# The expert feed-forward of a one-layer image and text model: two matmuls run as one stream, the second two tiles behind the first

## The diff under test

- TensorE issues block f + 2 of the first matmul, then block f of the second one, for all three groups of 128 tokens (`LEAD = 2`), across the borders of tiles and batches. The three outputs of a tile add up side by side. `h_hi`, `h_lo` and `gel` shrink from 8 to 4 blocks.
- ScalarE evaluates Gelu twice per block, once with the rounded output `h_hi` and once in full as `gel`; VectorE only subtracts. The rounding copies on ScalarE and VectorE are gone.
- ScalarE makes `x2s` (now in `res`, which holds three tiles), not VectorE.
- The raw weights and both split weights exist twice; the batch loop goes by pairs of batches, so that the set is a constant. `w1_lo`, `w2_lo` and `h_lo` lie at the same addresses as `w1_raw`, `w2_raw` and `gel`.
- Normalization: (y - mean) * gamma, then times the inverse deviation plus (z + beta), two operations on VectorE, spread between the `h_lo` of the next tile; the result goes into `Z`, from which it is stored. GpSimd's last addition is gone.

```diff
-NHA = 3
+NH = 4
+LEAD = 2
...
+        raw = ExitStack()
+        gel = sb("gel", [P, NH, CW], F32, raw)
+        w1_raw = sb("w1_raw", [P, 2 * TOPK, DH, F], F32, raw)
+        w2_raw = sb("w2_raw", [P, 2 * TOPK, FQ, D], F32, raw)
+        raw.close()
+        h_lo = sb("h_lo", [P, NH, CW], F32R, ff)
+        w1_lo = sb("w1_lo", [P, 2 * TOPK, DH, F], F32R, ff)
         w2_lo = sb("w2_lo", [P, 2 * TOPK, FQ, D], F32R, ff)
...
 # ScalarE
+            def make_x2s(b, c, j):
+                t = b * NT + c * TC + j
+                r = nrows(c, j)
+                wait_apart(act, out_ready, t - TC + 1)
+                act.activation(res[0:r, c, j, :], z_at(t, r), ACT.Identity, bias=nmr2[0:r, bass.ds(t, 1)],
+                               scale=rstd2[0:r, bass.ds(t, 1)]).then_inc(x2s_ready, 1)
...
                 for f in range(NF):
                     act.wait_ge(f_ready, n + f + 1)
-                    act.wait_ge(h_lod, n + f + 1)
-                    act.activation(gel[:, f % 4, 0:w], ps[:, f % 4, 0:w], ACT.Gelu,
+                    act.activation(h_hi[:, f % NH, 0:w], ps[:, f % 4, 0:w], ACT.Gelu, bias=b1_cur[:, f:f + 1])
+                    act.activation(gel[:, f % NH, 0:w], ps[:, f % 4, 0:w], ACT.Gelu,
                                    bias=b1_cur[:, f:f + 1]).then_inc(gelu_done, 1)
-                    if f < NHA:
-                        act.wait_ge(gelu_done, n + f + 1)
-                        act.activation(h_hi[:, f, 0:w], gel[:, f % 4, 0:w], ACT.Copy).then_inc(h_hid_act, 1)
-                    if c == 1 and f == 1 and has_next:
-                        split_w2(b + 1)
+                    if nx and f < TC:
+                        make_x2s(*nx[:2], f)
+                    if nx and f == 4:
+                        split_xf(*nx[:2], 0)
+                    if nx and f == 6:
+                        split_xf(*nx[:2], 1)
+                    if has_next and c == 1 and f in (5, 7):
+                        split_w1(b + 1, 1 - p, (f - 5) // 2)
+                    if has_next and c == 2 and f in (3, 5):
+                        split_w2(b + 1, 1 - p, (f - 3) // 2)
...
# VectorE, the part of a tile; nx is the next tile, nx2 the one after it
+                if nx:
+                    low_h(*nx[:2], 0)
+                for j in range(TC):
+                    add_y(b, c, j)
+                if nx:
+                    low_h(*nx[:2], 1)
+                for j in range(TC):
+                    stats3(b, c, j)
+                if nx:
+                    low_h(*nx[:2], 2)
+                for j in range(TC):
+                    aggr3(b, c, j)
...
+                scale3(b, c, 0)
+                if nx:
+                    low_h(*nx[:2], 3)
+                scale3(b, c, 1)
+                scale3(b, c, 2)
+                if c == 1 and has_next:
+                    low_w2(b + 1, 1 - p, 0)
+                if nx:
+                    low_h(*nx[:2], 4)
+                if nx2:
+                    low_xf(*nx2[:2], 0)
+                finish3(b, c, 0)
+                if nx:
+                    low_h(*nx[:2], 5)
+                finish3(b, c, 1)
+                if c == 0 and has_next:
+                    low_w1(b + 1, 1 - p, 0)
...
+                if nx:
+                    low_h(*nx[:2], 6)
+                if nx2:
+                    low_xf(*nx2[:2], 1)
+                finish3(b, c, 2)
...
# TensorE
+            def second(b, c, p, f):
+                t = b * NT + c * TC
+                k, q = f // FQ, f % FQ
+                pe.wait_ge(h_lod, NF * (b * NC + c) + f + 1)
+                if c == 0 and q == 0:
+                    pe.wait_ge(w2_lod, TOPK * b + k + 1)
+                for j in range(TC):
+                    r = nrows(c, j)
+                    if f == 0:
+                        pe.wait_ge(y_done, t + j + 1)
+                    for i, (H, W) in enumerate(((h_hi, w2_hi), (h_hi, w2_lo), (h_lo, w2_hi))):
+                        ins = pe.matmul(ps[0:r, Y0 + j, 0:D], H[:, f % NH, j * P:j * P + r],
+                                        w_at(W, p, k)[:, q * D:(q + 1) * D],
+                                        start=(f == 0 and i == 0), stop=(f == NF - 1 and i == 2))
+                    if f == NF - 1:
+                        ins.then_inc(y_ready, 1)
...
+            def ffn(b, c, p, has_next):
+                nx = after(b, c, p, has_next, 1)
                 for f in range(NF):
+                    if f + LEAD < NF:
+                        first(b, c, p, f + LEAD)
+                    elif nx:
+                        first(*nx, f + LEAD - NF)
+                    second(b, c, p, f)
+                    if nx and f in (2, 4):
+                        if f == 4:
+                            pe.wait_ge(xf_lod, DH * (b * NC + c + 1) + 1)
+                        turn_x2(*nx[:2], f // 2 - 1)
```

More of the change, by code:

```diff
@@ L139, in build @@
         ff = ExitStack()
-        x2s = sb("x2s", [P, TC, D], F32, ff)
-        xf_hi = sb("xf_hi", [P, DH, CW], F32R, ff)
-        xf_lo = sb("xf_lo", [P, DH, CW], F32R, ff)
+        res = sb("res", [P, NC, TC, D], F32, ff)
+        xf_hi = sb("xf_hi", [P, NC, DH, CW], F32R, ff)
+        xf_lo = sb("xf_lo", [P, NC, DH, CW], F32R, ff)
         small = sb("small", [NB, 16, NE], F32, ff)
@@ L148, in build @@
         beta_row = sb("beta_row", [P, D], F32, ff)
[L149 to L152, removed]
+        h_hi = sb("h_hi", [P, NH, CW], F32R, ff)
+        w1_hi = sb("w1_hi", [P, 2 * TOPK, DH, F], F32R, ff)
         w2_hi = sb("w2_hi", [P, 2 * TOPK, FQ, D], F32R, ff)
+        raw = ExitStack()
[5 more added lines that the diff above has]
+        w1_lo = sb("w1_lo", [P, 2 * TOPK, DH, F], F32R, ff)
         w2_lo = sb("w2_lo", [P, 2 * TOPK, FQ, D], F32R, ff)
-        w1_raw = sb("w1_raw", [P, TOPK, DH, F], F32, ff)
-        w2_raw = sb("w2_raw", [P, TOPK, FQ, D], F32, ff)
         b2_raw = sb("b2_raw", [P, TOPK, D], F32, ff)
@@ L276, in build @@
         rs3_done = sem("rs3_done")
-        nrm_done = sem("nrm_done")
         gam_done = sem("gam_done")
@@ L300, in nxt, with pairs, after @@
             return (b + 1, 0) if c == NC - 1 else (b, c + 1)
+        def pairs(eng, body):
+            with eng.Fori(0, NB - 2, 2) as b:
+                for p in range(2):
+                    for c in range(NC):
+                        body(b + p, c, p, True)
+            for p in range(2):
+                for c in range(NC):
+                    body(NB - 2 + p, c, p, p == 0)
+        def after(b, c, p, has_next, n):
+            for _ in range(n):
+                if c == NC - 1 and not has_next:
+                    return None
+                p = 1 - p if c == NC - 1 else p
+                b, c = nxt(b, c)
+            return b, c, p
         def wait_apart(eng, counter, value):
@@ L489, in add_beta, with add_b2 @@
                     pool.tensor_tensor(z_at(t + j, r), z_at(t + j, r), beta_row[0:r, :], ALU.add).then_inc(zbeta, 1)
-            def make_x2b(b, c, tiles=range(TC)):
+            def add_b2(b, c):
                 wait_apart(pool, b2_done, b + 1)
-                for j in tiles:
+                wait_apart(pool, xf_ready, DH * (b * NC + c + 1))
+                for j in range(TC):
                     r = nrows(c, j)
-                    pool.tensor_tensor(x2b[0:r, j, :], x2s[0:r, j, :], b2_sum[0:r, :], ALU.add
+                    pool.tensor_tensor(res[0:r, c, j, :], res[0:r, c, j, :], b2_sum[0:r, :], ALU.add
                                        ).then_inc(x2b_ready, 1)
@@ L516, in ffn @@
                                        ).then_inc(rs3_done, 1)
[L517 to L525, removed]
+            pairs(pool, ffn)
         @block.scalar
@@ L618, in _, with split_w1, split_w2 @@
             batches(act, body)
[L620 to L626, removed]
+            def split_w1(b, p, k):
+                wait_apart(act, w1_in[k], 16 * (b + 1))
+                act.activation(w_at(w1_hi, p, k), w_at(w1_raw, p, k), ACT.Copy).then_inc(w1_hid, 1)
+            def split_w2(b, p, k):
                 wait_apart(act, cur_w, b + 1)
                 wait_apart(act, w2_in, 16 * TOPK * (b + 1))
-                for k in range(TOPK):
-                    act.activation(w2_at(w2_hi, b, k), w2_raw[:, k].rearrange("p a b -> p (a b)"),
-                                   ACT.Copy, scale=w_cur[:, k:k + 1]).then_inc(w2_hid, 1)
+                act.activation(w_at(w2_hi, p, k), w_at(w2_raw, p, k), ACT.Copy, scale=w_cur[:, k:k + 1]
+                               ).then_inc(w2_hid, 1)
             def split_xf(b, c, h):
-                w = width(c)
+                w = width(c) + width(c) % 2
                 act.wait_ge(xf_ready, DH * (b * NC + c) + h + 1)
-                act.activation(xf_hi[:, h, 0:w], ps[:, XB, 0:w], ACT.Copy).then_inc(xf_hid, 1)
+                act.activation(xf_hi[:, c, h, 0:w], ps[:, XB, 0:w], ACT.Copy).then_inc(xf_hid, 1)
             split_xf(0, 0, 0)
@@ L645, in _, with ffn @@
                                accum_out=small[:, 9 + n, 1:2]).then_inc(r_a, 1)
```

(183 more changed lines are left out.)

81 lines of the change are left out of this document (26 added, 55 removed).

## The computation

```python
logits = jnp.mean(x, axis=1) @ Wr + br            # one choice per sequence
...
top_w, top_i = jax.lax.top_k(rw_tok, K)           # K = 2 of 8 experts
top_w = jax.nn.softmax(top_w, axis=-1)
h = jax.nn.gelu(jnp.einsum('nd,edf->enf', xf, W1) + b1[:, None, :], approximate=False)   # 256 -> 512
y = jnp.einsum('enf,efd->end', h, W2) + b2[:, None, :]                                   # 512 -> 256
out = jnp.einsum('ne,end->nd', w_dense, y).reshape(B, S, D)
out = _layer_norm(out + x, gamma, beta)
...
h = h + _L0_ffn_ref(_layernorm(h, axis=-1), ...)  # the last step of the model
```

## The kernel as it stood

| what | value |
|---|---|
| median of 3 runs | 1264.29 us (1257.73 to 1264.83) |
| the profiled execution's span | 1260.0 us |
| mean granted TensorE clock | 0.967 of full |
| PE busy | 1168.3 us, 93% of the span |
| DVE busy | 986.7 us, 78% |
| POOL busy | 559.8 us, 44% |
| ACT busy | 486.0 us, 39% |

### Its profile

The page is one execution under the profiler, slowest core; times in us unless marked ns, Lnnn a source line. Parts: engine busy times, 40 slices in busy tenths (PEclk is TensorE's granted clock), DMA queues, the critical chain, the costliest instruction groups (busy, mean ns, idle before and its releaser), DMA issues.

```text
span 1260.0 us, 27356 instructions
## 1 busy us (share of the span) xinstructions
PE 1168.3 (93%) x8062; PEld 1112.9 (88%) x8062; DVE 986.7 (78%) x2574; ACT 486.0 (39%) x988; POOL 559.8 (44%) x1009
## 2 busy tenths in 40 slices
PE   7789999999999999999999993899998989999997
PEld 6689989999899999999999992898898988989887
DVE  4758878788778788788787654798989888898986
ACT  2334434434343343343443332543434434354341
POOL 3324333443334343343334332555564747465564
PEclk8689989999999999999999996999999999999999
DMA  5000000000000000000000002202032120203000
GB/s 148 1 1 1 2 1 0 1 1 0 1 0 0 1 0 0 1 0 0 1 1 0 1 2 83 89 22 90 25 86 66 58 86 25 86 25 98 13 24 24
DMA packets 38842, 33.58 MB, mean 27 GB/s; under 512 B 12195, under 2 KB 34419, under 8 KB 38771
## 3 DMA queue, kind: packets, MB, share of 16 engines
q1 hardware_dynamic: 38771, 32.86, 8.6%
HBM read 23.83 MB, written 9.02 MB: 26 GB/s over the span
## 4 chain that ended last, share of the span: by engine, by line
PE 51%; DVE 27%; issue 11%; POOL 3%; ACT 3%; DVEq 2%; DMA 1%; SPq 1%; ACTq 0%; POOLq 0%
PE ps L1217 18%; PE ps L1146 16%; PE ps L1357 9%; PE ps L1086 5%; DVE x2s L975 3%; DVE h_lo L1053 3%; DVE xn L747 3%; DVE yb L965 3%; DVE h_hi L1046 2%; PE ps L1151 2%; POOL rs L515 2%; ACT PT_hi L596 1%; DVE PT_lo L873 1%; DVE w_lo L916 1%; DVE zs L832 1%
## 5 line engine op out<-in xcount | busy, mean ns | idle before, releaser
L1217 PE MATMUL ps<-V_hi,PT_hi 128*128 (+5 forms) x648 | 188.3, 291 | 0.0
L1217 PE MATMUL ps<-V_lo,PT_hi 128*128 (+5 forms) x648 | 186.2, 287 | 0.0
L1217 PE MATMUL ps<-V_hi,PT_lo 128*128 (+5 forms) x648 | 185.8, 287 | 0.0
L658 ACT ACTIVATE gel<-ps,b_cur 128x384 f32<-128x384 f32 (+1 forms) x192 | 106.6, 564 | 204.6 <-PE ps L1146 141.9
L1357 PE MATMUL ps<-w_hi,h_hi 128*128 (+3 forms) x576 | 175.0, 304 | 3.4
L569 ACT ACTIVATE probs<-ps,smax 128x1101 f32<-128x1101 f32 (+1 forms) x72 | 85.0, 1180 | 212.5 <-DVE smax L807 212.5
L1357 PE MATMUL ps<-w_lo,h_hi 128*128 (+3 forms) x576 | 162.4, 282 | 0.0
L1357 PE MATMUL ps<-w_hi,h_lo 128*128 (+3 forms) x576 | 162.3, 282 | 0.0
L1146 PE MATMUL ps<-xT_hi,G_hi 128*128 (+3 forms) x432 | 149.8, 347 | 1.3 <-DVE G_lo L792 1.3
L1146 PE MATMUL ps<-xT_lo,G_hi 128*128 (+3 forms) x432 | 143.5, 332 | 0.0
L1146 PE MATMUL ps<-xT_hi,G_lo 128*128 (+3 forms) x432 | 143.3, 332 | 0.0
(11 more groups left out here) (182 smaller groups left out, 3035.1 us busy)
## 6 DMA issues: line engine op xcount, KB each, us to landing
w_raw<-in_L_ffn_W SPq DMA_DIRECT2D x32, 512.0 KB, 5.3
out<-ob SPq DMA_DIRECT2D x64, 128.0 KB, 1.7
b_raw<-in_L_ffn_b SPq DMA_DIRECT2D x16, 128.0 KB, 4.6
img<-in_x SPq DMA_DIRECT2D x2, 784.0 KB, 5.3
posb<-in_L_tok_pos SPq DMA_DIRECT2D x1, 1024.0 KB, 8.9
Z<-in_txt SPq DMA_DIRECT2D x1, 616.0 KB
out<-ob SPq DMA_DIRECT2D x8, 77.0 KB
wq_sb<-in_L_attn_Wq SPq DMA_DIRECT2D x1, 256.0 KB, 6.2
```

The lines of the kernel that those rows point to most:

```text
L658: act.activation(gel[:, f % 4, 0:w], ps[:, f % 4, 0:w], ACT.Gelu, bias=b1_cur[:, f:f + 1]).then_inc(gelu_done, 1)
L1217: m = pe.matmul(ps[0:r, OB, 0:D], PT[0:kr, kt, 0:r], v_at(V, b, kt, kr), start=(n == 0), stop=(n == 3 * NT - 1))
```

## Timing with the edit

The kernel now needs 3.8% less time.

The changed kernel takes 1213.58 us (median of 4 runs, 1207.79 to 1218.26) against 1262.6 us of the kernel before in the same comparison: a ratio of 0.9621, 95% interval 0.9589 to 0.9653. That is 49 us less. The second matmul runs two blocks of hidden features behind the first (`LEAD = 2`), not two tiles; `gel` had four blocks already, so that only `h_hi` and `h_lo` shrink.

A forecast was written before the change was run, and what follows sets the result against it. It took TensorE, not kept full, to bound the kernel: 1264 - 48 (holes closed) + 7 (given back) + 1 (tail) = 1224 us, set to 1220 because the profiled run lies 4 us under the median; range 1207 to 1242 us.

The forecast's parts named there:

- The size of the holes: TensorE, feed-forward part: 52 us of work in about 58 us per batch, 6 us of holes; 48 us to win.
- The reason for the holes: TensorE: most open with the wait for x2s (20 us in 390) and h_lo late behind VectorE's casts and normalization.
- The lag: Two blocks between first and second matmul give each h about 4 us for a chain of 0.58 + 0.58 + 0.6 us.
- the room that was forecast: ScalarE, with a second Gelu and x2s but 9 fewer copies, goes from 25 to about 37 of 52 us.
- What is given back: Weight splits and normalization between two h_lo, and narrow room ahead of xf_lo, cost 0.3 us per tile, 7 us.
- the tail: End of the kernel: grows by 1 us at most.
- The 4 us that the prediction took off for the profiled execution: The profiled run lies 4 us under the median, so the likeliest time is 1220 us, from a sum of 1224.
- The other side: ScalarE: Identity between Gelus loads tables, 1.28 us each way, six per tile: about 1280 us; slower by over 1%: 0.05.

## Review

### Why the prediction was right, and where its reason was not

**The size of the holes: right, a little low.** The prediction put TensorE's own work at 52 us of the 58 that a batch took, so 48 us to win in 8 batches. TensorE's part from the first to the last feed-forward matmul fell from 470.9 to 424.0 us, by 46.9, and the four last batches take 51.7 us each ((1208.36 - 1003.59 + 2.1) / 4, where 2.1 us are the two first blocks issued ahead). A count of the time from start to start of each kind of matmul gave this bound; the busy column, which showed 54 of 58, would have hidden a third of it. The 58 us were low: from the first matmul of a batch to that of the next it is 58.8 (961.17 to 1020.00), so a batch had 7 us to win and not 6.

**The reason for the holes: wrong.** The prediction said that most of them came from VectorE's load: x2s and the casts to h_hi in the queue ahead of h_lo. With the new order and all that work put back on VectorE, the kernel took 1222.42 us, and VectorE was busy for 51 to 53 of 58 us against 51 before the change. An engine as full and a faster kernel: its load was not what cost the time. The work moved is worth the last 0.9%. (The old tile's normalization, which the prediction named beside them, does count, but only under the new order, as the next paragraph shows.) With that work moved to ScalarE and nothing else changed, the kernel took 1259.9 us, as before (ratio 0.9996), and with x2s alone moved 1260.23; the wait for x2s, about 22 us in the list of before, became a wait for h_lo. These two runs alone would not settle it, for in both an h_lo fell beside GpSimd's additions and took up to 3.81 us, where the longest of before took 1.74.

**The main cause: TensorE's order, which needs VectorE's.** What closed the holes is the lag of two blocks between the first matmul and the second, with the old tile's normalization spread between the h_lo. With one constant changed, a lag of one block instead of two, the kernel took 1245.6 us instead of 1213.6: 32 of the 49 us, by the medians. With the spread taken back it took 1404.0. Four kernels make a square; in all four ScalarE has the second Gelu and x2s.

| | VectorE: old tile's normalization first, then h_lo | VectorE: normalization (in the upper row, its last two steps) spread between the h_lo |
|---|---|---|
| TensorE: eight first blocks, then the second matmul | 1259.9 us | 1262.3 us |
| TensorE: the second matmul two blocks behind | 1404.0 us | 1213.6 us |

(The lower row also has the weights stored twice and the shorter normalization; their share was not measured.) With TensorE's old order the second matmul begins right behind the last first block, and whatever delays an h then reaches TensorE. One delay is ScalarE's pace: it starts 1.3 us behind the first matmul, which takes 8.5 us, and needs 9.2 us for the Gelus of a tile (1026.05 to 1035.30 us in the kernel with the spread queue), while it waits in the second matmul for up to 7.8 us at a stretch. The other is VectorE beside GpSimd: in the same tile the second matmul, begun at 1033.52, stood for 2.26 us because two h_lo took 3.60 us beside GpSimd's additions. Such holes and the slower clock behind them are some 23 us of that run, so its 1262.3 us are not the worth of the old order alone; by estimate that would be about 1240. One second block behind every first one asks for one h every 2 us, all the time, and ScalarE keeps up: its longest wait is 2.2 us, and TensorE waits once for h_lo, 1.0 us at the very first block. An h_lo of 2.46 us beside GpSimd's additions costs it nothing there. But at the border of tiles this stream has one first block, 1.06 us, between the end of a tile and the next use of an h; a normalization that goes through GpSimd and stands undivided in VectorE's queue holds it up there, and the 23 holes of up to 7 us cost 138 us and a part of the clock.

The Trainium skill says of this in Perfetto Trace Analysis, section Optimization Strategy, that where a kernel has regimes with different contended engines, interleaving them may help besides working on each. The trace agrees, if the helpers' queues are spread too: in 400 us ScalarE's waits for TensorE went from 20 (123.6 us, old order with the spread queue) to 148 (104.9 us), and the kernel is 49 us shorter, but with VectorE's normalization undivided it took 1404.0 us.

That the number held is in part luck. The bound on TensorE's work does not ask why the holes are there, and the change happened to hold the spread in VectorE's queue, which the prediction counted only as a small cost, 0.3 us per tile.

**The lag: right.** The prediction set about 4 us of lag against a chain of 0.58 + 0.58 + 0.6 us. With a lag of one block, half of it, the kernel took 1245.61 us, a ratio of 0.9899 instead of 0.9621. ScalarE had the room that was forecast: 39 to 40 of 58 us.

**What is given back: nearly its size, in another place.** The prediction gave back 7 us, 0.3 us per tile, for weight splits and normalization between two h_lo, and 1 us for the tail. In the tiles nothing is given back beyond the one wait of 1.0 us, and the time behind the last matmul is the same (7.9 and 8.0 us). Instead the loop's two jumps back cost 3.7 us and the slow matmuls behind one of them 1.6. The 4 us that the prediction took off for the profiled execution set a span against a time; a run's time is about 2 us over its span (1218.26 against 1216.3). That 1213.6 us came and not 1220 is mostly the seventh microsecond of each batch; the four runs lie from 1207.8 to 1218.3.

**The other side: not met.** The prediction weighed a table load for each Identity between two Gelus, and held it unlikely. The kernels that have this order show the one load per turn of the loop that was there before (6 in 400 us in the kernel with only the work moved), and none between Gelu and Identity.

### What to carry to other kernels

A wait that the profile lists names the last to arrive, not the cause: taking the listed one away (22 us) gained nothing, because the next in the queue came as late, in part since it now met GpSimd's additions. Where two matmul phases share helpers, look at the longest waits of the helpers beside their total; if they idle in one phase and lag in the other, interleave the phases, and spread in each helper's queue what hangs on another engine, or the interleaving makes it worse. Look also at the longest single operation of a helper beside its mean: where it is several times as long, see what ran beside it. For the bound, count the starts of matmuls, not busy time.

### What the runs showed of the hardware that was not expected

- An h_lo that takes 0.56 us alone took 2.46 us when GpSimd ran three additions of 2.12 us together, beginning at about the same time. VectorE and GpSimd in the changed kernel:

```profile
1059.96 0.56 DVE L975 TENSOR_TENSOR h_lo<-gel,h_hi 128x384 fp32r<-128x384 f32 x1 [0.95 <-ACT gel L679]
...
1062.08 2.46 DVE L975 TENSOR_TENSOR h_lo<-gel,h_hi 128x384 fp32r<-128x384 f32 x1 [0.78 <-ACT gel L679]
```

```profile
1062.00 2.12 POOL L506 TENSOR_TENSOR Z<-Z,beta_row 128x256 f32 x3
```

  The lag hid this. In TensorE's old order it did not: with the spread queue two such h_lo, 1034.78 to 1038.38 us, beside GpSimd additions that ended at 1037.96, opened a hole of 2.26 us in TensorE, and with only the work moved to ScalarE one h_lo took 3.81 us beside six additions of 2.41 and 2.12 us. The Trainium skill, SBUF — State Buffer, section SBUF: two separate sides, says that VectorE with two inputs in SBUF and a GpSimd operation that reads SBUF share a port pair as a lock: the one that starts first has it for its whole instruction, and the other waits. The traces agree in kind: h_lo, with two inputs in SBUF, took 1.9 us more beside additions of 2.12 us. They show more than one instruction's wait: the h_lo was held up by three additions in a row, and by six.
- In the changed kernel TensorE stood for 1.79 and 1.87 us, waiting for nothing that the profile shows, at the two places where the loop over pairs of batches jumps back; at the border of two batches at 1020.00 us the kernel before goes on without a hole. The cause was not sought.
- Behind the first of these holes the clock fell to its lower level, 1.2 GHz, for 3.7 us: matmuls of 384 columns came every 0.32 us instead of 0.176, and the granted clock is 0.57 from 896 to 900 us and 0.83 from 893 to 903. Behind the second hole, of the same length, it did not fall. Its slow matmuls cost 1.6 us (3.73 us for six and nine matmuls that take 2.12 elsewhere).
